# The first group's x1 turned by TensorE in its first layer, and the mask copies and warm-up matmuls placed anew

## The chip, the cores and the metric

One core of a Trainium2 chip runs the kernel. The metric is device time in microseconds (us). The kernel before takes 446.29 us, the median of three runs (445.64 to 446.54).

## What is computed

```python
w = weights[conditions]                        # one 64 x 64 matrix per batch
x = x + einsum('bct,bcd->bdt', x, w)           # x is 64 batches x 64 x 512
q, k, v = x Wq^T, x Wk^T, x Wv^T               # 16 heads of 32
q = q * min(precision, 4)                      # per batch
scores = where(causal, q k^T / sqrt(32), min)
x = x + (softmax(scores) v) Wo^T
```

Everything is fp32. The result of the first line is called x1 below.

## The kernel before

The 64 batches are worked in 8 groups of 8 batches, which are 512 rows of 512 features. A group's x1 is four tiles (`p` = 0 to 3) of 128 rows (two batches) x 512 features. The projections contract over features, so they need x1 with its features on the partitions: `x1T`, kept as two tensors, `x1T_h` (rounded to fp32r) and `x1T_l` (the rest), and each weight likewise turned and split into `_h` and `_l`. A product is then three matmuls, low x high, high x low and high x high, over four chunks of 128 features.

The first layer is `half_layer(a)` (L770 and on): four fp32 matmuls with the condition weights `w_sb` (identity added, so that x is added for nothing) as the stationary operand and x as the moving one, giving the natural x1 of tiles 2a and 2a+1 in the PSUM tile `score`. Its last matmul adds 1 to `layer_full`.

For all groups but the first, x1 is turned by VectorE in blocks of 32 x 32 (`turn_x1`) and by sixteen DMAs on SyncE's queue (`move_turned`). For the first group, TensorE does it: `x1_copy` (ScalarE) and `x1_copy_0` (VectorE) bring x1 from `score` to SBUF, `transpose_x1_0` turns it into the two banks of the PSUM tile `av`, and `x1T_high_0` (ScalarE) and `x1T_low_0` (VectorE) split it.

The order on each engine is written out by hand, with semaphores between the engines. TensorE starts with warm-up matmuls on an identity, turns the first piece of Wq, does the first layer and the transposes of x1, and then `first_section`: `first_q` in two halves (the first q projection, by 256 rows), and in turn a transposed piece of a weight (`transpose_weight`, 4 transposes) and a projection of 12 matmuls, `q1`, `k0`, `k1`, `q2`, scores of the first half, `q3`, the first layer of group 1, `k2`, `k3`, `v0` and so on. `k3` needs the last piece of Wk split (`wkT_h` by ScalarE, then `wkT_l` by VectorE). `v0` needs all four chunks of Wv split.

Wv takes another way: it is turned by VectorE in blocks (`turn_wv`), moved by sixteen DMAs (`move_wv`, L227) into the place of `attnT_h`, and split by `wv_hi` on ScalarE and `wv_lo` on VectorE.

SyncE's queue is strictly in order. In the first section it is:

```python
sp.wait_ge(layer_full, 2)
load_x(1)
load_w(1, W1_SP, [w_loaded] * GB)
sp.dma_start(raw["wo"], w_chunks["wo"]).then_inc(raw_loaded["wo"], 16)
move_wv()
```

`layer_full` = 2 means that both halves of the first layer have read x. GpSimd's queue has the same wait ahead of its four condition weights of group 1. On ScalarE, `first_section` has in order: two pieces of Wk, k0, a piece of Wq, k1, a piece of Wq, a piece of Wk, four `wv_hi`, four `x1_copy` of group 1, the last piece of Wk, the first exponentials. VectorE has the additions of the identity to `w_sb` (`add_eye_0`, `add_eye`), the low parts, the scaling of q, and the softmax's mask, maximum and sum.

Before the first layer VectorE makes `eye` (two copies of `ident`) and `mask` (two copies of `tri`, which GpSimd makes), then `add_eye_0(0)`.

Of the kernel before, what the change touches and what calls it, by code (L numbers as in the profile page):

```python
# [16 lines left out]
def cond_attention_kernel(nc, x, cond_index, precision, cond_w, wq, wk, wv, wo, out):  # L17
# [66 lines left out]
    with ExitStack() as ctx:  # L84
# [51 lines left out]
        def bank_of(sec, f):  # L136
            b = sec.bank(f)
            return (work, av)[b // 2][:, b % 2, :]

# [218 lines left out]
        def _(act):  # L358
# [21 lines left out]
            def x1T_high_0(p):  # L380
                act.wait_ge(x1_0_full, p + 1)
                copy(x1T_h[:, :, p * P:(p + 1) * P], av[:, p % 2, :].rearrange("q (c t) -> q c t", c=C)
                     ).then_inc(x1T_high, 1)
# [42 lines left out]
            def first_section(sec):  # L426
                weight_high(sec, "wk", 0)
                weight_high(sec, "wk", 1)
# [54 lines left out]
            x1_copy(0, 0, 0)  # L483
            x1T_high_0(0)
            x1T_high_0(1)
            x1_copy(0, 0, 2)
# [10 lines left out]
        def _(dve):  # L497
# [12 lines left out]
            def x1T_low_0(p):  # L510
                dve.wait_ge(x1T_high, p + 1)
                nc.vector.tensor_tensor(x1T_l[:, :, p * P:(p + 1) * P],
                                        av[:, p % 2, :].rearrange("q (c t) -> q c t", c=C),
# [108 lines left out]
            def first_section(sec):  # L622
                q_scale(sec, 0)
                turn_wv(0)
# [7 lines left out]
                weight_low(sec, "wq", 3)  # L632
                add_eye(1)
                q_scale(sec, 2)
                mask_scores(0, 0)
# [87 lines left out]
            dve.wait_ge(tri_ready, 1)  # L723
            nc.vector.tensor_copy(mask[0:HALF, :], tri[0:HALF, 0:HALF]).then_inc(mask_ready, 1)
            nc.vector.tensor_copy(mask[HALF:P, :], tri[HALF:P, HALF:P]).then_inc(mask_ready, 1)
# [3 lines left out]
            add_eye_0(1)  # L729
            x1_copy_0(1)  # L730
            x1T_low_0(0)
            x1T_low_0(1)
            x1_copy_0(3)
            x1T_low_0(2)
            x1T_low_0(3)
# [3 lines left out]
            dve.wait_ge(mask_ready, 2)  # L739
# [11 lines left out]
        def _(pe):  # L751
# [27 lines left out]
            def first_layer_0(a):  # L779
                pe.wait_ge(w_0_ready, a + 1)  # L780
                pe.wait_ge(x0_loaded[a], 32)
                half_layer(a)
# [10 lines left out]

            def transpose_x1_0(p):

                pe.wait_ge(x1_0_copied if p % 2 else x1_copied, p // 2 + 1)
                if p >= 2:
                    pe.wait_ge(x1T_low, p - 1)
                for c in range(C):
                    last = nc.tensor.transpose(av[:, p % 2, c * P:(c + 1) * P], gens[0][:, p, c * P:(c + 1) * P],  # L800
                                               ident[:, :])
                last.then_inc(x1_0_full, 1)
# [239 lines left out]
```

## Time and profile before

| | |
|---|---|
| median of 3 runs | 446.29 us (445.64 to 446.54) |
| the profiled execution | 445.32 us, span 443.6 us |
| TensorE (PE) busy | 435.1 us, 98% of the span |
| VectorE (DVE) busy | 282.9 us, 64% |
| ScalarE (ACT) busy | 129.5 us, 29% |
| GpSimd (POOL) busy | 129.9 us, 29% |

A row of the trace names the engine, the line of the kernel, the operation, and output<-input by the program's names, with the partitions x elements of each; the `x` before a number is a count of instructions. PEld is TensorE's loading of weights. An engine with a q behind it (SPq, ACTq) is the part of it that issues DMAs. Times are us from the start of the span, and [idle before <-releaser] is the engine's wait ahead of the row. The chain of waits goes back from the last instruction to what released each.

### The profile page before, as it was taken

How to read it: one execution, taken by the hardware profiler on the slowest of the kernel's cores; microseconds unless marked ns; L12 is line 12 of the kernel's file. 1: busy time of each engine (PE TensorE's matmuls, PEld its weight loads, DVE VectorE, ACT ScalarE, POOL GpSimd, SP SyncE). 2: the span in 40 equal slices, each digit the busy share in tenths (PEclk: the TensorE clock that was granted, in tenths of full speed). 3: DMA queues.
4: the chain of work that ended last, by engine and by line, in shares of the span. 5: the costliest groups of instructions: out<-in, count | busy, mean ns of one | idle time of the engine just before them, and what ended most of it. 6: DMA issues, size and time to landing. Idle time of an engine off the chain costs nothing.

```text
span 443.6 us, 13487 instructions
## 1 busy us (share of the span) xinstructions
PE 435.1 (98%) x5876; PEld 349.7 (79%) x5876; DVE 282.9 (64%) x354; ACT 129.5 (29%) x207; POOL 129.9 (29%) x80
## 2 busy tenths in 40 slices
PE   7899999999999999999999999999999999999997
PEld 6787776888878888788887888788887788888876
DVE  2739995588537865378635885468844686457742
ACT  2327353134132331324113340313413232123300
POOL 3103450165003630056200670017500463015600
PEclk9999999999999999999999999999999999999999
DMA  6964422433233332414324241243320313200242
GB/s 188 313 184 104 110 47 52 105 79 93 84 85 67 94 117 72 100 41 105 106 50 103 61 114 72 49 108 88 105 79 20 80 39 98 74 3 1 73 121 95
DMA packets 40059, 39.70 MB, mean 89 GB/s; under 512 B 9042, under 2 KB 25794, under 8 KB 40002
## 3 DMA queue, kind: packets, MB, share of 16 engines
q1 hardware_dynamic: 39106, 37.90, 32.4%
q8 instruction: 46, 0.75, 0.7%
q10 hardware_dynamic: 672, 0.84, 0.7%
q0 software_dynamic: 224, 0.12, 0.1%
q14 instruction: 11, 0.09, 0.1%
HBM read 13.66 MB, written 8.39 MB: 50 GB/s over the span
## 4 chain that ended last, share of the span: by engine, by line
PE 91%; DVE 3%; POOL 1%; ACT 1%; DMA 1%; ACTq 1%; issue 1%; DVEq 0%
PE work L811 54%; PE work L852 19%; PE score L894 5%; PE av L911 5%; PE score L774 3%; PE av L811 2%; DMA w_sb<-in_L_cond_weights_dram 1%; POOL prob L339 1%; PE work L824 1%; ACT x L372 1%; DVE rowmax L584 1%; DVE turned_x L552 1%; DVE prob L577 1%; POOL prob L334 0%; DVE wvT_l L525 0%
## 5 line engine op out<-in xcount | busy, mean ns | idle before, releaser
L334 POOL TENSOR_TENSOR prob<-prob,rowmax 128x1024 f32<-128x1024 f32 x32 | 61.4, 1920 | 249.2 <-DVE rowmax L584 249.2
L339 POOL TENSOR_TENSOR prob<-prob,rowinv 128x1024 f32<-128x1024 f32 x32 | 62.9, 1965 | 28.6 <-DVE rowinv L590 28.5
L588 DVE TENSOR_REDUCE rowsum<-prob 128x16 f32<-128x1024 f32 x32 | 39.0, 1218 | 22.6 <-ACT prob L418 22.6
L811 PE MATMUL work<-wvT_h,x1T_l 128*128 128x512 f32 x124 | 49.3, 398 | 0.2 <-DVE wvT_l L525 0.2
L577 DVE TENSOR_TENSOR prob<-score,mask 128x1024 f32<-128x1024 f32 x32 | 38.6, 1210 | 16.4 <-PE score L894 16.4
L372 ACT ACTIVATE KT<-work 128x512 f32<-128x512 f32 x30 | 17.9, 598 | 104.6 <-PE work L811 104.0
L811 PE MATMUL work<-wvT_h,x1T_h 128*128 128x512 f32 x124 | 48.4, 390 | 0.0
L811 PE MATMUL work<-wvT_l,x1T_h 128*128 128x512 f32 x124 | 48.3, 390 | 0.0
L811 PE MATMUL work<-x1T_h,wqT_l 128*128 128x512 f32 x116 | 47.5, 410 | 0.3 <-DVE x1T_l L557 0.3
L811 PE MATMUL work<-x1T_h,wkT_l 128*128 128x512 f32 x120 | 47.0, 392 | 0.0
L811 PE MATMUL work<-x1T_l,wkT_h 128*128 128x512 f32 x120 | 46.7, 389 | 0.0
L811 PE MATMUL work<-x1T_h,wkT_h 128*128 128x512 f32 x120 | 46.7, 389 | 0.0
L418 ACT ACTIVATE prob<-prob 128x1024 f32<-128x1024 f32 x32 | 33.9, 1059 | 43.8 <-POOL prob L334 43.8
L811 PE MATMUL work<-x1T_h,wqT_h 128*128 128x512 f32 x116 | 45.4, 391 | 0.0
L811 PE MATMUL work<-x1T_l,wqT_h 128*128 128x512 f32 x116 | 45.3, 390 | 0.0
L852 PE MATMUL work<-woT_h,attnT_l 128*128 128x512 f32 x112 | 43.7, 390 | 0.0
L852 PE MATMUL work<-woT_l,attnT_h 128*128 128x512 f32 x112 | 43.6, 389 | 0.0
L852 PE MATMUL work<-woT_h,attnT_h 128*128 128x512 f32 x112 | 43.6, 389 | 0.0
L565 DVE TENSOR_TENSOR QT<-work,beta 128x512 f32<-128x512 f32 x30 | 20.6, 688 | 35.6 <-PE work L811 35.5
L596 DVE STREAM_TRANSPOSE probT<-prob 128x1024 f32<-128x1024 f32 x32 | 39.2, 1227 | 6.2 <-PE av L911 5.3
L584 DVE TENSOR_REDUCE rowmax<-prob 128x16 f32<-128x1024 f32 x32 | 38.9, 1217 | 0.8
L603 DVE TENSOR_TENSOR attnT_l<-av,attnT_h 128x512 fp32r<-128x512 f32 x28 | 17.8, 675 | 31.9 <-ACT attnT_h L372 31.9
(124 smaller groups left out, 679.4 us busy)
## 6 DMA issues: line engine op xcount, KB each, us to landing
probT<-probT SPq DMA_DIRECT2D x64, 128.0 KB, 2.3
out_dram<-x SPq DMA_DIRECT2D x31, 256.0 KB, 2.0
x_sb<-in_x_dram SPq DMA_DIRECT2D x30, 256.0 KB, 4.5
x1T<-turned_x SPq DMA_DIRECT2D x112, 64.0 KB
prob<-in_L_cond_Wk_dram SPq DMA_DIRECT2D x2, 512.0 KB, 7.2
x<-in_L_cond_Wv_dram SPq DMA_DIRECT2D x1, 1024.0 KB, 7.2
x<-in_L_cond_Wo_dram SPq DMA_DIRECT2D x1, 1024.0 KB, 6.2
attnT_h<-V SPq DMA_DIRECT2D x16, 64.0 KB, 2.6
```

Of the source, the lines that this page charges most:

```text
L334: nc.gpsimd.tensor_tensor(prob[:, c], prob[:, c], broadcast(rowmax, c), ALU.subtract).then_inc(shifted, 1)
L339: nc.gpsimd.tensor_tensor(prob[:, c], prob[:, c], broadcast(rowinv, c), ALU.mult).then_inc(normed, 1)
L372: return nc.scalar.activation(o, i, ACT.Copy)
L418: nc.scalar.activation(prob[:, c], prob[:, c], ACT.Exp, scale=INV_SQRT).then_inc(exped, 1)
L577: nc.vector.tensor_tensor(prob[:, c].rearrange("q (r p) k -> q r p k", r=R), score[:, :, n * 256:(n + 1) * 256].rearrange("q r (p k) -> q ...
L584: nc.vector.reduce_max(rowmax[:, c, :], prob[:, c], AX_X).then_inc(maxed, 1)
L588: nc.vector.reduce_sum(rowsum[:, c, :], prob[:, c], AX_X).then_inc(summed, 1)
L596: nc.vector.transpose(probT[:, c % 2, 1:3, :].rearrange("q h (s k) -> q h s k", k=B32), prob[:, c].rearrange("q s (h k) -> q h s k", h=2)) ...
L811: last = nc.tensor.matmul(bank, left[a](c), right[b](c), start=(n == 0), stop=(n == 3 * C - 1))
L852: last = nc.tensor.matmul(bank, a[:, c, p * P:(p + 1) * P], w[:, c, :], start=(c == 0 and a is low), stop=(c == C - 1 and w is wT_h["wo"] ...
L894: last = nc.tensor.matmul(score[b2 * HALF:(b2 + 1) * HALF, r, (c % 2 * PAIRS + p) * S:(c % 2 * PAIRS + p + 1) * S], QT[r * HD:(r + 1) * HD ...
L911: last = nc.tensor.matmul(av[r * HD:(r + 1) * HD, b2, (c % 2 * PAIRS + p) * S:(c % 2 * PAIRS + p + 1) * S], V[b2 * HALF:(b2 + 1) * HALF, p ...
```

## The change

The first group's `x1T` comes straight out of the first layer. `turned_layer_0(a)` takes x as the stationary operand (64 partitions x 128 features) and the condition weights as the moving one (64 columns), so that each of 16 small matmuls gives a 128 x 64 piece of x1T. Half 0 goes into `av`, half 1 into banks 2 and 3 of `score` (`x1T_bank_0`). The transposes are gone. The natural x1, which the residual needs at the end of the group, is still made by `half_layer`: half 0 between the two turned halves, half 1 after both halves of `first_q`, behind the transposes of `wq1` and `wk0`. The copies of x1 are moved behind the splits accordingly. The copies of the mask move from the front of VectorE to the place ahead of the second addition of the identity, and the warm-up matmuls are 10 and 16 of 32 x 64 outputs in place of 6 and 8 of 128 x 128.

```diff
--- before.py
+++ after.py
@@ -136,6 +136,10 @@
         def bank_of(sec, f):
             b = sec.bank(f)
             return (work, av)[b // 2][:, b % 2, :]
+
+        def x1T_bank_0(p):
+
+            return (av, score)[p // 2][:, p // 2 * 2 + p % 2, :]
 
         full = [sem(f"full{b}") for b in range(BANKS)]
         emptied = [sem(f"emptied{b}") for b in range(BANKS)]
@@ -378,8 +382,8 @@
                      bank_of(sec, f).rearrange("q (c e) -> q c e", c=C)).then_inc(high_done, 1)
 
             def x1T_high_0(p):
-                act.wait_ge(x1_0_full, p + 1)
-                copy(x1T_h[:, :, p * P:(p + 1) * P], av[:, p % 2, :].rearrange("q (c t) -> q c t", c=C)
+                act.wait_ge(x1_0_full, p // 2 + 1)
+                copy(x1T_h[:, :, p * P:(p + 1) * P], x1T_bank_0(p).rearrange("q (c t) -> q c t", c=C)
                      ).then_inc(x1T_high, 1)
 
             def wv_hi(c):
@@ -425,6 +429,7 @@
 
             def first_section(sec):
                 weight_high(sec, "wk", 0)
+                x1_copy(0, 0, 2)
                 weight_high(sec, "wk", 1)
                 k_copy(sec, 0)
                 weight_high(sec, "wq", 2)
@@ -480,10 +485,9 @@
                         x1T_hi(g + 1, c)
 
             weight_high(section_first, "wq", 0)
-            x1_copy(0, 0, 0)
             x1T_high_0(0)
             x1T_high_0(1)
-            x1_copy(0, 0, 2)
+            x1_copy(0, 0, 0)
             x1T_high_0(2)
             x1T_high_0(3)
             weight_high(section_first, "wq", 1)
@@ -510,7 +514,7 @@
             def x1T_low_0(p):
                 dve.wait_ge(x1T_high, p + 1)
                 nc.vector.tensor_tensor(x1T_l[:, :, p * P:(p + 1) * P],
-                                        av[:, p % 2, :].rearrange("q (c t) -> q c t", c=C),
+                                        x1T_bank_0(p).rearrange("q (c t) -> q c t", c=C),
                                         x1T_h[:, :, p * P:(p + 1) * P].bitcast(F32), ALU.subtract
                                         ).then_inc(x1T_low, 1)
 
@@ -621,6 +625,7 @@
 
             def first_section(sec):
                 q_scale(sec, 0)
+                x1_copy_0(3)
                 turn_wv(0)
                 weight_low(sec, "wk", 0)
                 turn_wv(1)
@@ -630,8 +635,12 @@
                 weight_low(sec, "wk", 1)
                 weight_low(sec, "wq", 2)
                 weight_low(sec, "wq", 3)
+                dve.wait_ge(tri_ready, 1)
+                nc.vector.tensor_copy(mask[0:HALF, :], tri[0:HALF, 0:HALF]).then_inc(mask_ready, 1)
+                nc.vector.tensor_copy(mask[HALF:P, :], tri[HALF:P, HALF:P]).then_inc(mask_ready, 1)
                 add_eye(1)
                 q_scale(sec, 2)
+                dve.wait_ge(mask_ready, 2)
                 mask_scores(0, 0)
                 mask_scores(0, 1)
                 weight_low(sec, "wk", 2)
@@ -720,23 +729,16 @@
             dve.wait_ge(ident_ready, 1)
             nc.vector.tensor_copy(eye[0:HALF, :], ident[0:HALF, 0:HALF]).then_inc(eye_ready, 1)
             nc.vector.tensor_copy(eye[HALF:P, :], ident[HALF:P, HALF:P]).then_inc(eye_ready, 1)
-            dve.wait_ge(tri_ready, 1)
-            nc.vector.tensor_copy(mask[0:HALF, :], tri[0:HALF, 0:HALF]).then_inc(mask_ready, 1)
-            nc.vector.tensor_copy(mask[HALF:P, :], tri[HALF:P, HALF:P]).then_inc(mask_ready, 1)
             dve.wait_ge(eye_ready, 2)
             add_eye_0(0)
             weight_low(section_first, "wq", 0)
             add_eye_0(1)
+            for p in range(PAIRS):
+                x1T_low_0(p)
             x1_copy_0(1)
-            x1T_low_0(0)
-            x1T_low_0(1)
-            x1_copy_0(3)
-            x1T_low_0(2)
-            x1T_low_0(3)
             weight_low(section_first, "wq", 1)
             dve.wait_ge(beta_loaded, 16)
             nc.vector.tensor_scalar(beta[:, :], beta[:, :], BETA_MAX, None, ALU.min).then_inc(beta_ready, 1)
-            dve.wait_ge(mask_ready, 2)
             dve.wait_ge(beta_ready, 1)
             first_section(section_first)
             with dve.Fori(1, G - GENS, GENS) as g:
@@ -776,10 +778,17 @@
                                                 x_sb[h * HALF:(h + 1) * HALF, a, m, :], start=True, stop=True)
                 last.then_inc(layer_full, 1)
 
-            def first_layer_0(a):
+            def turned_layer_0(a):
+
                 pe.wait_ge(w_0_ready, a + 1)
                 pe.wait_ge(x0_loaded[a], 32)
-                half_layer(a)
+                for m in range(2):
+                    for c in range(C):
+                        for h in range(2):
+                            last = nc.tensor.matmul(x1T_bank_0(2 * a + h)[:, c * P + m * HALF:c * P + (m + 1) * HALF],
+                                                    x_sb[h * HALF:(h + 1) * HALF, a, m, c * P:(c + 1) * P],
+                                                    w_sb[h * HALF:(h + 1) * HALF, a, m, :], start=True, stop=True)
+                last.then_inc(x1_0_full, 1)
 
             def first_layer(g):
                 pe.wait_ge(w_ready, g)
@@ -790,16 +799,6 @@
                     pe.wait_ge(masked, (g - 1) * C)
                 half_layer(0)
                 half_layer(1)
-
-            def transpose_x1_0(p):
-
-                pe.wait_ge(x1_0_copied if p % 2 else x1_copied, p // 2 + 1)
-                if p >= 2:
-                    pe.wait_ge(x1T_low, p - 1)
-                for c in range(C):
-                    last = nc.tensor.transpose(av[:, p % 2, c * P:(c + 1) * P], gens[0][:, p, c * P:(c + 1) * P],
-                                               ident[:, :])
-                last.then_inc(x1_0_full, 1)
 
             def product(sec, f, left, right, ready=None):
                 bank = start_fill(sec, f)
@@ -923,8 +922,10 @@
             def first_section(sec):
                 first_q(sec, 0)
                 transpose_weight(sec, "wq", 1)
+                transpose_weight(sec, "wk", 0)
                 first_q(sec, 1)
-                transpose_weight(sec, "wk", 0)
+
+                half_layer(1)
                 project_T(sec, "q", 1)
                 transpose_weight(sec, "wk", 1)
                 project_T(sec, "k", 0)
@@ -993,18 +994,15 @@
             def warm_up(n):
 
                 for _ in range(n):
-                    nc.tensor.matmul(av[:, 0, 0:P], ident[:, :], ident[:, :], start=True, stop=True)
+                    nc.tensor.matmul(av[0:B32, 0, 0:HALF], ident[:, 0:B32], ident[:, 0:HALF], start=True, stop=True)
 
             pe.wait_ge(ident_ready, 1)
-            warm_up(6)
+            warm_up(10)
             transpose_weight(section_first, "wq", 0)
-            warm_up(8)
-            first_layer_0(0)
-            transpose_x1_0(0)
-            transpose_x1_0(1)
-            first_layer_0(1)
-            transpose_x1_0(2)
-            transpose_x1_0(3)
+            warm_up(16)
+            turned_layer_0(0)
+            half_layer(0)
+            turned_layer_0(1)
             first_section(section_first)
             for g in range(1, G - 1):
                 section(steady(g))
```

## Rows read from the trace of the kernel before

**Rows 1.** Stretches of the span, TensorE: length, busy us (instructions), granted clock, DMA share, GB/s

```profile
0.00:10.54 10.54, 7.40 (x41) 1.00 0.68 178
16.79:44.97 28.18, 27.97 (x272) 1.00 0.65 160
44.97:61.58 16.61, 16.08 (x316) 1.00 0.41 95
61.58:443.60 382.02, 378.66 (x5212) 1.00 0.29 77
```

**Rows 2.** Chain of waits, 0 to 62 us: start, us, what

```profile
6.33 4.21 DMA w_sb<-in_L_cond_weights_dram
...
10.73 0.29 DVE w_sb L535
...
17.04 1.43 PE work L824 x12
...
18.46 0.44 PE av L767 x4
...
36.38 1.06 PE score L774 x8
...
37.46 2.07 ACT x L372 x4
...
40.05 0.69 DVE wkT_l L501
...
40.74 2.40 DVE turned_x L552 x4
```

**Rows 3.** Timeline, TensorE: start, us, instruction, count, wait before

```profile
1.66 2.93 PE L996 MATMUL av<-ident 128*128 128x128 f32 x12 [1.66 <-POOL ident L316]
...
5.23 2.67 PE L996 MATMUL av<-ident 128*128 128x128 f32 x16
...
12.27 1.09 PE L774 MATMUL score<-x_sb,w_sb 64*64 64x512 f32 x8
...
41.43 0.39 PE L811 MATMUL av<-x1T_h,wkT_l 128*128 128x512 f32 x1
...
44.97 0.50 PE L811 MATMUL work<-wvT_h,x1T_l 128*128 128x512 f32 x1 [0.21 <-DVE wvT_l L525]
...
59.71 1.58 PE L911 MATMUL av<-probT,V 64*32 64x64 f32 x128 [0.23 <-DVE woT_l L501]
```

**Rows 4.** Timeline, ScalarE

```profile
14.77 1.09 ACT L372 ACTIVATE x1T_h<-av 128x512 fp32r<-128x512 f32 x2 [0.75 <-PE av L800]
...
35.23 2.19 ACT L372 ACTIVATE wvT_h<-attnT_h 128x512 fp32r<-128x512 f32 x4 [0.99 <-DMA attnT_h<-V]
```

**Rows 5.** Timeline, SyncE's queue

```profile
13.47 2.60 SPq L215 DMA_DIRECT2D x_sb<-in_x_dram  x4
...
21.15 0.59 SPq L271 DMA_DIRECT2D x<-in_L_cond_Wo_dram  x1
...
22.31 10.64 SPq L227 DMA_DIRECT2D attnT_h<-V  x16
```

**Rows 6.** Waits of SyncE's queue, 0 to 60 us: total, times, longest

```profile
SPq L227 <- DVE V L520: 0.6, 1, 0.6
```

**Rows 7.** DMA issues of 32 to 33 and 7.2 to 7.7 us: KB, us to landing

```profile
attnT_h<-V SPq DMA_DIRECT2D x2, 64.0 KB, 2.7
...
prob<-in_L_cond_Wk_dram SPq DMA_DIRECT2D x1, 512.0 KB, 5.0
```

**Rows 8.** Weight loads by shape, 59 to 61.5 and 31 to 33.1 us: busy, mean ns, idle

```profile
L911 PEld LDWEIGHTS av<-probT,V 64*32 64x32 f32 x128 | 1.4, 105 | 0.6 <-issue 0.6
...
L894 PEld LDWEIGHTS score<-KT,QT 32*64 32x64 f32 x128 | 1.7, 130 | 0.4 <-issue 0.4
```

**Rows 9.** Timeline, VectorE

```profile
8.32 0.29 DVE L535 TENSOR_TENSOR w_sb<-w_sb,eye 128x128 f32<-128x128 f32 x1
...
29.23 0.69 DVE L501 TENSOR_TENSOR wqT_l<-work,wqT_h 128x512 fp32r<-128x512 f32 x1 [2.52 <-ACT wqT_h L372]
```

## The prediction

> **What bounds the kernel now.** I read the page first, then the busy shares by stretch, then the chain of waits of the first 62 us, the timelines of the engines around it, and last SyncE's queue. TensorE is busy for 27.97 of 28.18 us from 16.79 to 44.97 us, for 16.08 of 16.61 us up to 61.58 us and for 378.66 of 382.02 us after that [rows 1]. So it has no room to catch up: a microsecond lost ahead of about 62 us is lost at the end, and only 0.5 us of idle time could soak something up before that. A microsecond won at the start is kept only if no other engine becomes the last to arrive in the first section.
>
> That is the point to look at. TensorE's one wait between 16.79 and 44.97 us is the 0.21 us just ahead of the first value projection (`v0`, at 44.97), released by VectorE's `wvT_l` [rows 3]. It is short, but it shows that a second chain arrives at the same moment. That chain starts where the last DMA of the turned Wv lands: ScalarE copies `wvT_h` four times, 35.23 to 37.42 [rows 4], and from 37.46 the next group's x1 four times (2.07 us), then `wkT_h`; from 40.05 VectorE makes `wkT_l` (0.69) and four turns of x1 (2.40) [rows 2], and then the last three `wvT_l`, the last of which releases `v0`. From 35.23 to 44.97 that is 9.74 us with no hole. The x1 copies also need the first half of group 1's matmuls, which end at 36.38 + 1.06 = 37.44 [rows 2], so the DMA side and TensorE's side are level at 37.46, to 0.04 us. Whatever makes the Wv DMAs later makes `v0` later.
>
> The Wv DMAs hang on SyncE's queue, which is in order: it waits for `layer_full` = 2, issues four loads of x (from 13.47), four condition weights, Wo (21.15 to 21.74), then sixteen moves of Wv (22.31 to 32.95) [rows 5]. Ahead of the moves it waits 0.6 us for VectorE's turned Wv [rows 6]. An issue takes 0.66 us (10.64 / 16), so the last one begins near 32.3 and, at 2.7 us from issue to landing [rows 7], lands at 35.0. Nothing there is limited by bandwidth; it is a row of issues.
>
> **The change, part by part.**
>
> *x1T straight from TensorE.* Removed are 16 transposes behind four copies. Added are 2 x 16 matmuls with x as the stationary operand, in two row halves. An fp32 matmul shows in the trace as two pairs of load and matmul (the four of `half_layer` are x8 [rows 3]), so one `turned_layer_0` is 32 pairs, whose loads take 32 x 128 = 4096 columns. No row of before has this shape. The nearest is the attention product, also in two row halves: 128 loads of 32 columns, 4096 columns, are busy for 1.4 us [rows 8], and its matmuls for 1.58 us [rows 3]. The score product, in four row groups, loads 128 x 64 = 8192 columns in 1.7 us [rows 8]: twice the row groups, twice the columns, nearly the same time. So loads of different row groups run side by side, and I take 1.58 us. The lower bound is `half_layer`, over the same x: 1.06 us [rows 2]. The upper bound is one pair after another, at the 0.11 us of a weight transpose (0.44 / 4 [rows 2]): 3.5 us.
>
> The Trainium skill, page "TensorE: Matmul & The Clock Gate", section "LDWEIGHTS (loading the stationary operand)", speaks against the swap: a load is paid by its columns, whatever its rows, at columns / 1.2 ns. By that, 32 loads of 128 columns one by one make an estimated 3.4 us, and two side by side 1.7 us. The trace's attention product agrees with the second; the first is a rival below.
>
> When does it start? The second half waits for the condition weights of batches 4 to 7. Their last DMA lands at 6.33 + 4.21 = 10.54, and VectorE's addition ends at 11.02 [rows 2]. No issue ahead of it is moved, so this stays. Before, TensorE stood in the transposes of the first half and began the second at 12.27, ending at 13.36 [rows 3]. Now `turned_layer_0(1)` begins at 11.07 and ends at 12.65. The first half is no limit: VectorE's first addition, at 8.32 behind the mask copies [rows 9], can only come earlier, and 0.3 + 1.58 + 1.06 us behind 8.3 is 11.2 at the latest.
>
> From there: ScalarE's last two `x1T_h` take 1.09 us [rows 4], 12.69 to 13.78, and VectorE's last `x1T_l` ends 0.04 + 0.69 later, 14.5 (a split of this size takes 0.69 [rows 2]). The first two `x1T_l` stand behind the addition that ends at 11.02 and are done at 12.3, before 12.65. TensorE runs `first_q` half 0 (1.43), `wq1` (0.44), `wk0` (0.44), `first_q` half 1 (1.43) [rows 2], with boundaries at 12.65, 14.08, 14.52, 14.96 and 16.39. The `x1T_l` at 14.5 is hidden behind the transposes of `wk0`. Those need Wk, issued before 7.7 us and 5.0 us in landing [rows 7]: there by 12.7. Then comes `half_layer(1)`, 1.06, to 17.45, and `q1` starts. In the chain of before `q1` starts at 18.46 + 0.44 = 18.90 [rows 2]. **Gain on TensorE at `q1`: 1.45 us.**
>
> *The natural x1 made later.* `half_layer(1)` is what raises `layer_full` to 2. Before: 13.36. After: 17.45, **4.09 us later**, since it now stands behind both halves of `first_q` and two transposed weights. On that count wait SyncE's whole queue, GpSimd's four condition weights, and two copies of x1. On SyncE the four x loads, four weights and Wo are 8.27 us of issues (13.47 to 21.74 [rows 5]) that move as a block. The moves of Wv could have begun at 21.74 but for their own wait, so they now begin at 21.74 + 4.09 = 25.83, not 22.31: **3.5 us later**. VectorE's turned Wv is ready by then (22.3 before, and about the same now: one x1 copy of 0.6 us stands ahead of it, behind a `q0` that is done 1.4 us sooner). All sixteen move along, and `wvT_h` begins at 38.75 in place of 35.23. Behind it in ScalarE's order stand the x1 copies, `wkT_h` and the rest, unchanged, 9.74 us, so `v0` starts at 48.5 instead of 44.97. TensorE, 1.45 us ahead, reaches `k3` at 41.43 - 1.45 = 40.0 [rows 3] and waits for `wkT_l` until 40.74 + 3.5 = 44.2: 4.2 us. From `k3` to the wait at `v0` are 3.33 us, so there it waits another 1.0. GpSimd's four weights are used at 36.38 [rows 2]: 4 us later costs nothing.
>
> *Mask copies.* Two VectorE copies leave the front, where they hold up only the first addition, for a place where VectorE has holes of 2.5 us [rows 9]: 0. Without the hole it is at most two splits, 1.4 us, ahead of a score product at 31 us; a gain is excluded, as the second addition waits for its DMA.
>
> *Warm-up.* 6 and 8 wide matmuls become 10 and 16 narrow ones. Before, 12 pairs take 2.93 us, 0.24 each with their tail, and the next 16 take 2.67, 0.17 each [rows 3]: slow spacing first, faster later, though the granted clock is shown as 1.00, the 2.4 GHz level, from 0 to 10.54 us as later [rows 1]. With half the streamed columns I take 0.12, and half of that once fast: 20 pairs to 4.1, transposes to 5.2, 32 pairs by 9.0 even if all are slow, and near 8 if not. The first addition is done at 8.6 at the latest, and 9.0 + 1.58 + 1.06 = 11.6 is the worst at fast matmuls. Between 0 and, at the full 0.24 each, 3 us of delay; I take 0.
>
> **The sum.** `v0` moves by +3.5 us, and the later stages give back 0.5 us at best [rows 1], which I leave out, as the engines that end those waits move along. The profiled execution was 445.32 us (span 443.6 and 1.72 around it) and becomes 448.8. The median of the runs, 446.29, is 0.97 us above that execution, so the forecast is **449.8 us**. With the turned half at 1.06 us, `first_q` begins at 12.3, `layer_full` comes at 17.1 and the time is 449.5; at 3.5 us it comes at 19.4, and the time is 451.7.
>
> **Rivals.**
> - *The gain stays.* If the moves of Wv could be issued faster than 0.66 us each, or their lateness stopped in the first section, the time is 446.29 - 1.45 = 444.8. For it: TensorE is the bottleneck by its share, and its wait at `v0` is only 0.21 us. Against it: the tie at 37.46 and SyncE's only 0.6 us of slack. It holds only if the moves' start slips by less than that.
> - *The stationary x is dear.* Loads of 128 columns go one by one: 3.5 us for the turned half, `layer_full` 6.0 us later, 451.7.
> - *The clock.* Narrow warm-ups leave TensorE at slow spacing, so that the turned half and the first `first_q` half take double, +3.0 us. Or the new wait of 4.2 us ahead of `k3` brings it back: `k3` (2.7 us) doubled, less the 1.0 us wait that it covers, +1.7. That gives 451.5 to 452.8. No row of before has so long an idle stretch, so nothing excludes it.
> - *It meets in the middle.* If the engines close up by 2.6 us or more, the result is within 0.9 us of before. I see no hole in the 9.74 us from which it could come.
>
> **How the numbers follow.** Forecast 0.62; gain stays 0.08; dear loads 0.11; clock 0.14; middle 0.05. The likeliest gives 449.8. The range runs from 448.0 (0.5 us soaked up, 0.3 for a short turned half, 1.0 for the spread of execution and runs) to 452.2, which takes in the dear loads and most of the clock. Less than 0.2% (0.9 us) can't be told from no change. Faster by over 0.2% has 0.08, within it 0.05, slower 0.87.
>
> **What would show it.** In the profile after: 32 pairs of the turned half in about 1.6 us from 11.1; `q1` about 1.4 us earlier; SyncE's first x load near 17.5, its moves of Wv from 25.8; `wvT_h` near 38.7, released by the DMA; TensorE idle ahead of `k3` (about 4 us) and `v0` (about 1 us), and as busy as before from there on. I'm wrong if SyncE's x loads start by 14 us, if the chain no longer passes through `wvT_h`, or if TensorE's matmuls ahead of 20 us take twice their time.

## The result and the profile after

The changed kernel takes 450.11 us (median of 4 runs, 449.07 to 450.68). The kernel before, run beside it, takes 445.97 us (4 runs, 444.74 to 446.54). The ratio is 1.0095, 95% interval 1.0074 to 1.0116: slower by about 4.1 us. The forecast was 449.8, within 448.0 to 452.2. The profiled execution took 449.07 us, with a span of 447.4 us, against 445.32 and 443.6: 3.75 us more.

TensorE's timeline of the changed kernel around the first layer; the columns are start, duration, engine, line, operation, operands, count, and the wait ahead:

```profile
1.66 2.34 PE L997 MATMUL av<-ident 128*32 128x64 f32 x20 [1.66 <-POOL ident L320]
3.93 1.12 PE L769 MATMUL work<-ident,prob 128*128 128x128 f32 x4
4.98 2.11 PE L997 MATMUL av<-ident 128*32 128x64 f32 x32
7.96 2.00 PE L788 MATMUL av<-w_sb,x_sb 64*128 64x64 f32 x32 [0.88 <-DVE w_sb L539]
9.90 1.09 PE L776 MATMUL score<-x_sb,w_sb 64*64 64x512 f32 x8
10.98 2.00 PE L788 MATMUL score<-w_sb,x_sb 64*128 64x64 f32 x32
...
16.83 1.09 PE L776 MATMUL score<-x_sb,w_sb 64*64 64x512 f32 x8
17.85 0.50 PE L810 MATMUL av<-x1T_h,wqT_l 128*128 128x512 f32 x1
```

The second turned half starts at 10.98 and takes 2.00 us. The second natural half comes at 16.83, where before it was 12.27 [rows 3]. `q1` starts at 17.85, 0.8 us earlier than in the trace of before, where its first matmul is

```profile
18.66 0.48 PE L811 MATMUL av<-x1T_h,wqT_l 128*128 128x512 f32 x1
```

TensorE alone is ahead at this point. SyncE's queue shows what that cost (the same columns):

```profile
18.03 2.60 SPq L219 DMA_DIRECT2D x_sb<-in_x_dram  x4
21.41 4.27 SPq L204 DMA_DIRECT2D w_sb<-in_L_cond_weights_dram  x4
25.73 0.59 SPq L275 DMA_DIRECT2D x<-in_L_cond_Wo_dram  x1
26.36 12.74 SPq L231 DMA_DIRECT2D attnT_h<-V  x16
```

Against [rows 5] the whole block has slipped by 4.56 us, the moves of Wv by 4.05 us, and the sixteen issues take 12.74 us and not 10.64. The chain of waits now runs through that queue, where before it ran through TensorE (start, duration, what):

```profile
16.90 1.06 PE score L776 x8
18.03 0.65 SPq L219
...
26.36 1.48 SPq L231
27.88 0.98 SPq L231
...
32.80 1.78 SPq L231
...
38.49 2.00 DMA attnT_h<-V
40.51 2.19 ACT wvT_h L376 x4
42.70 1.94 ACT x L376 x4
44.64 0.50 ACT wkT_h L376
45.16 0.70 DVE wkT_l L505
...
45.91 4.78 PE av L810 x12
```

Three of the sixteen issues are long, 1.48, 0.98 and 1.78 us against 0.60 for the others. ScalarE's `wvT_h` starts at 40.51, not 35.23 [rows 4]. `k3` starts at 45.91, behind the one large wait of TensorE after its start (who waited for whom: us in total, times, longest):

```profile
PE av L810 <- DVE wkT_l L505: 5.1, 1, 5.1
```

The twelve matmuls of `k3` take 4.78 us, and the stretches say why (length, busy us (count), granted clock, DMA share, GB/s):

```profile
42.00:44.00 2.00, 0.00 (x0) 0.71 1.00 229
44.00:46.00 2.00, 0.09 (x1) 0.50 0.54 125
46.00:48.00 2.00, 2.00 (x5) 0.50 0.01 4
48.00:50.00 2.00, 2.00 (x6) 0.58 0.13 31
50.00:52.00 2.00, 2.00 (x12) 1.00 0.43 100
```

TensorE has been idle since 40.83; the granted clock goes from 1.00 (2.4 GHz) to 0.50 (1.2 GHz) near 43 us and comes back near 49.7 us, with `k3` running since 45.91. `v0` starts at 50.87 instead of 44.97 [rows 3], 5.9 us later:

```profile
50.87 0.48 PE L810 MATMUL work<-wvT_h,x1T_l 128*128 128x512 f32 x1
```

VectorE had its last `wvT_l` done at 48.17 + 1.85 = 50.02, so the last 0.85 us are those of the slow `k3`:

```profile
48.17 1.85 DVE L529 TENSOR_TENSOR wvT_l<-attnT_h,wvT_h 128x512 fp32r<-128x512 f32 x3
```

The attention product starts at 65.36 instead of 59.71 [rows 3].

So at the end of the first section the changed kernel is 5.6 us behind, and the whole execution ends only 3.75 us behind. A table below finds 1.8 of the 1.9 us between the two.

### The profile page after: what moved, and what is told of

It is laid out like the page before. It is cut to its first block, busy times and chain, and to the rows that moved or that the text cites. A ratio compares the mean times of both kernels' runs of the same rounds, so it can differ in the third digit from the quotient of the medians.

```text
span 447.4 us, 13630 instructions
## 1 busy us (share of the span) xinstructions
PE 436.7 (98%) x5948; PEld 351.2 (78%) x5948; DVE 282.0 (63%) x354; ACT 128.9 (29%) x207; POOL 129.5 (29%) x80
## 4 chain that ended last, share of the span: by engine, by line
PE 88%; SPq 4%; DVE 2%; ACT 2%; DMA 1%; issue 1%; POOL 1%; ACTq 1%; DVEq 0%
PE work L810 53%; PE work L851 19%; PE score L893 5%; PE av L910 5%; PE score L776 3%; SPq L231 3%; PE av L810 1%; PE work L823 1%; DMA w_sb<-in_L_cond_weights_dram 1%; SPq L219 1%; DVE rowmax L588 1%; SPq L204 1%; DVE prob L581 1%; ACT wvT_h L376 0%; PE av L788 0%
## 5 line engine op out<-in xcount | busy, mean ns | idle before, releaser
L581 DVE TENSOR_TENSOR prob<-score,mask 128x1024 f32<-128x1024 f32 x32 | 38.6, 1210 | 16.5 <-PE score L893 16.5
```

The source lines that it names most:

```text
L581: nc.vector.tensor_tensor(prob[:, c].rearrange("q (r p) k -> q r p k", r=R), score[:, :, n * 256:(n + 1) * 256].rearrange("q r (p k) -> q ...
```

## The experiments

All ran beside the kernel before, whose median was 445.46 us for the first four rows of the table, 445.2 us for the next three and 445.23 us for the last three. The ratios are the recorded ones; they aren't the quotients of these medians. "Mean clock" is the granted clock of TensorE over an execution: 0.992 stands for about 7 us at 0.50, 0.996 for about half of that. The four executions of the changed kernel all show 0.992. Of the 80 executions of the kernel before, three have a mean clock under 0.997.

| label | median us (n) | ratio to before, 95% | executions with a mean clock under 0.997 |
|---|---|---|---|
| b_sp_late | 449.83 (6) | 1.0086 (1.0060 to 1.0112) | 6 of 6 |
| a_wo_late | 448.54 (11) | 1.0054 (1.0035 to 1.0074) | 10 of 11 |
| a_moves_split | 448.35 (12) | 1.0048 (1.0021 to 1.0075) | 8 of 12 |
| a_half_first | 445.35 (12) | 1.0010 (0.9986 to 1.0034) | 4 of 12 |
| a_filled | 448.93 (6) | 1.0070 (1.0044 to 1.0097) | 0 of 6 |
| b_warm_small | 444.07 (11) | 0.9969 (0.9955 to 0.9982) | 0 of 11 |
| c_split_wide | 446.12 (12) | 1.0009 (0.9984 to 1.0034) | 9 of 12 |
| b_warm_14 | 447.77 (12) | 1.0047 (1.0025 to 1.0069) | 6 of 12 |
| b_masks_late | 446.25 (12) | 1.0018 (0.9997 to 1.0039) | 7 of 12 |
| c_front_filled | 445.64 (12) | 1.0001 (0.9986 to 1.0016) | 0 of 12 |

### SyncE's queue late, nothing else (b_sp_late)

```diff
                     sp.wait_ge(layer_full, 2)
+                    sp.wait_ge(full[section_first.bank("q0")], section_first.filled("q0"))
                     load_x(1)
```

> The kernel before with one wait added: SyncE's queue starts group 1's loads only when q0 is full (about 18.2 us) and not at 13.4. TensorE, ScalarE, VectorE and the warm-up are as before. Theory (late SyncE queue): the Wv moves start near 26.5 instead of 22.3 and run into the same stretches of waiting among the issues, ScalarE's wvT_h starts near 40.5, k3 waits about 3.5 us (TensorE is 0.8 us later than in the changed kernel), v0 starts at 50 to 51, and the time is that of the changed kernel, 449.5 to 450.5. Rival (the loss is in TensorE's own added work or in its warm-up): this kernel has none of it and stays within 0.5 us of 446.0.

It takes 449.83 us. From its trace, TensorE's timeline at `k3` and `v0`:

```profile
45.29 0.50 PE L812 MATMUL av<-x1T_h,wkT_l 128*128 128x512 f32 x1 [3.92 <-DVE wkT_l L502]
...
50.09 0.48 PE L812 MATMUL work<-wvT_h,x1T_l 128*128 128x512 f32 x1
```

SyncE's first load is issued at 18.58, `wvT_h` starts at 39.89, TensorE waits 3.92 us, and the clock falls there as well, from about 45.7 to 49.1 us. A late SyncE queue alone costs 4.4 us, with no turned layer, no moved matmul and the old warm-up in it. The rival that put the loss into TensorE's own work is out. The two kernels aren't slow by the same sum, though: the changed one is another 0.8 us behind at `v0` (50.87 against 50.09), and makes it up later, as the table of the warm-ups below shows.

### The natural half first (a_half_first)

```diff
-            return (av, score)[p // 2][:, p // 2 * 2 + p % 2, :]
+            return av[:, p % 2, :]
...
             half_layer(0)
+            pe.wait_ge(w_0_ready, 2)
+            pe.wait_ge(x0_loaded[1], 32)
+            half_layer(1)
+            pe.wait_ge(x1T_low, 2)
             turned_layer_0(1)
...
                 transpose_weight(sec, "wq", 1)
-                transpose_weight(sec, "wk", 0)
                 first_q(sec, 1)
-
-                half_layer(1)
+                transpose_weight(sec, "wk", 0)
...
                     sp.wait_ge(layer_full, 2)
+                    sp.wait_ge(x1_0_full, 2)
```

GpSimd's wait for the same count gets the same addition.

> The changed kernel with the natural x1 of tiles 2 and 3 made ahead of their turned x1 (which then goes into the two banks of av again), so that SyncE's and GpSimd's loads may start when the second turned half has read x and the weights, near 14.1 us, not at 18.0. Theory: the moves of Wv start near 22.4 with no long issues, wvT_h near 35.3, no wait at k3, clock 1.00; v0 is then bound by the Wv side as in before, 45.0, and the time is 445.6 to 446.3, no change against before. Rival (the turned layer itself costs): it has both turned halves in full and would stay at 448 or more.

It takes 445.35 us, no change against before, with all 32 small matmuls of both turned halves in it. Its SyncE queue starts at 14.23, the moves at 22.71:

```profile
14.23 2.60 SPq L219 DMA_DIRECT2D x_sb<-in_x_dram  x4
17.61 4.26 SPq L204 DMA_DIRECT2D w_sb<-in_L_cond_weights_dram  x4
21.91 0.75 SPq L276 DMA_DIRECT2D x<-in_L_cond_Wo_dram  x1
22.71 11.98 SPq L231 DMA_DIRECT2D attnT_h<-V  x16
```

`v0` starts at 45.69, 0.7 us later than before. With the same turned layer, bringing the queue 3.8 us forward removes the loss: the place of the natural half is the cause, not the turning. The moves took 11.98 us, though, not the 10.64 that I had counted on ("no long issues" missed), and `k3` waited 0.68 us. The kernel also has the new warm-up, which alone gives 444.07 us (b_warm_small); measured from there, 1.3 us of loss are left, and four of its twelve executions have a low clock.

### Wo behind the moves (a_wo_late), and six moves on ScalarE (a_moves_split, a_split_look)

```diff
                     load_w(1, W1_SP, [w_loaded] * GB)
+                    move_wv()
                     sp.dma_start(raw["wo"], w_chunks["wo"]).then_inc(raw_loaded["wo"], 16)
-                    move_wv()
```

> The changed kernel with one issue moved: Wo is loaded behind the sixteen moves of Wv and not ahead of them. Theory: the moves start 0.6 us earlier (25.7) and lose their two long issues (2.1 us together), wvT_h starts near 37.9 instead of 40.5, k3 waits 2.5 us instead of 5.1, the clock stays at 1.00, and v0 starts at 47.5 instead of 50.9: time 446.8 to 447.6. If the long issues have another cause than the 1 MB of Wo ahead of them, only the 0.6 us come back, the clock falls as before, and the time is near 449.5.

It takes 448.54 us: neither of the two. In its trace the sixteen issues still take 11.97 us with no Wo ahead of them, so the 1 MB is not what makes some of them long. What does is open: across the traces the sixteen took 10.44 to 12.74 us, with Wo ahead of both the shortest and the longest. In this execution the second half's condition weights also came 0.6 us later (VectorE's addition at 11.23, against 10.63), which took up what moving Wo had won: the moves start at 26.34, as in the changed kernel at 26.36. `wvT_h` starts at 39.76, TensorE waits 3.87 us, the clock falls all the same, and `v0` starts at 50.98.

In a_moves_split Wo is behind the moves too, SyncE issues the first ten of them and ScalarE the last six:

```diff
+    SP_MOVES = 10
...
                 weight_high(sec, "wq", 3)
+                act.wait_ge(wv_turned, C)
+                for n in range(SP_MOVES, R * R):
+                    k, i = n // R, n % R
+                    act.dma_start(moved_wv[k * B32:(k + 1) * B32, :, i * P:(i + 1) * P],
+                                  turned_wv[i * B32:(i + 1) * B32, k:R * C:R, :, :].rearrange("q c p b -> q c (p b)")
+                                  ).then_inc(wv_moved, 16)
                 weight_high(sec, "wk", 2)
```

> As the one with Wo behind the moves, and the last six of the sixteen moves are issued by ScalarE's queue, in its idle time behind the fourth piece of Wq. Theory: the last move lands near 35, wvT_h starts by 35.2 as in before, ScalarE's x1 copies wait for TensorE again, no wait at k3, clock 1.00, v0 at 44.2: TensorE's 0.8 us gain at q1 is kept, time 445.0 to 445.4, a little faster than before. Rival (the loss has a part that doesn't hang on Wv): the time stays above 447.

> The kernel with split moves once more, for its trace: if this execution has a mean clock of 0.992, the stretches of the granted clock show whether it's low in the first 15 us (narrow warm-ups), around 40 us (a wait ahead of k3), or elsewhere. If it's at 1.00, it repeats the trace at hand: span near 442.

The profiled execution has no wait at `k3` and took 443.84 us, less than expected, although `wvT_h` (35.98, not 35.2) and `v0` (45.55, not 44.2) came later than expected; the stops in the table of the warm-ups below are gone in it. The second look took 445.4 us with `v0` at 46.48, its condition weights late (the addition at 12.19). The median is 448.35 us, and the executions fall into two kinds: the four with a mean clock of 0.999 or 1.00 took 443.84 to 446.00 us, the eight below that (six at 0.992, two at 0.996) 447.13 to 449.66. By its median the rival came true: part of the loss doesn't hang on Wv. In the traces the lateness of Wv is repaired, and something else lowers the clock in most executions.

### The wait ahead of k3 filled (a_filled)

```diff
                 project_T(sec, "k", 2)
+                pe.wait_ge(emptied[sec.bank("k3")], sec.before("k3"))
+                for _ in range(20):
+                    nc.tensor.matmul(av[:, 0, 0:P], ident[:, :], ident[:, :], start=True, stop=True)
                 project_T(sec, "k", 3)
```

> The changed kernel with 20 matmuls of the identity (results are overwritten) put ahead of k3, where TensorE waits 5.1 us, so that it isn't idle there. SyncE, Wv and k3's release are untouched. Theory (the wait itself costs about 4.4 us at v0, and the fall of the granted clock to 0.50 that it brings costs another 0.9 us): k3 starts at 45.9 as in the changed kernel but at full clock, takes 2.75 us and not 4.8, v0 starts at 50.0 and not 50.9, waiting for wvT_l; mean clock 1.00, time 448.9 to 449.3. Rival (the fall of the clock comes from the narrow warm-ups or the turned layer at the start, and not from this wait): the mean clock stays at 0.992 and the time at 450.

448.93 us, and a mean clock of 0.999 or 1.00 in all six executions. `k3` starts as late as before and runs at full speed, and TensorE then waits for the Wv chain:

```profile
46.19 0.50 PE L810 MATMUL av<-x1T_h,wkT_l 128*128 128x512 f32 x1 [0.23 <-DVE wkT_l L505]
50.37 0.50 PE L810 MATMUL work<-wvT_h,x1T_l 128*128 128x512 f32 x1 [0.72 <-DVE wvT_l L529]
```

With the wait filled, the clock stays up, as theory had it. By the ratios (1.0070 against 1.0095) the fall is worth 0.25%, 1.1 us, with intervals that overlap. The rest is the lateness itself.

### Where else the clock falls (c_split_wide, c_front_filled)

c_split_wide is a_moves_split with the warm-up of before; c_front_filled is a_moves_split with six wide matmuls ahead of the second turned half:

```diff
-            warm_up(10)
+            warm_up(6)
...
-            warm_up(16)
+            warm_up(8)
```

```diff
             half_layer(0)
+            for _ in range(6):
+                nc.tensor.matmul(work[:, 1, 0:P], ident[:, :], ident[:, :], start=True, stop=True)
             turned_layer_0(1)
```

> The changed kernel with Wo behind the moves, six of the moves on ScalarE's queue, and the warm-up of before (6 and 8 wide matmuls). If the narrow warm-ups are what lowers the clock in some executions, every execution has a mean clock of 1.00 and the time is 444.0 to 445.0, faster than before by about 0.2%. If it's something else (the turned layer with its small matmuls, or the short waits of the first section), about half of the executions are again at 0.992 and near 449.

> The kernel with split moves, and six wide matmuls of the identity (results are overwritten) between the natural half 0 and the second turned half, where TensorE waits 1 to 2 us for the condition weights. In the trace of the same kernel with the wide warm-up the granted clock fell to 0.50 from 12.7 to 19.2 us behind such a wait. Theory (the idle time there, behind the small matmuls of the turned half, lowers the clock in about half of the executions and costs 2 to 4 us): mean clock 1.00 in nearly all executions and a median of 444.0 to 445.0. Rival (the clock falls for another reason, in the first section): half of the executions again at 0.992 and a median above 447.

c_split_wide: 446.12 us, which is neither of the two times expected, and nine of twelve executions low (three at 0.992, six at 0.996). So the clock falls without the narrow warm-up; whether that makes the fall longer is open, as a_moves_split has six at 0.992. The three executions at 1.00 took 442.78 to 443.75 us, some 2 us less than before. Most of that is not the turned layer's: the stops in the table of the warm-ups below are gone in this kernel, and b_warm_small, which has lost them too, takes 444.07 us. The trace shows the place of the fall:

```profile
10.05 1.09 PE L787 MATMUL score<-x_sb,w_sb 64*64 64x512 f32 x8
12.96 3.68 PE L799 MATMUL score<-w_sb,x_sb 64*128 64x64 f32 x32 [1.81 <-DVE w_sb L550]
```

```profile
10.00:12.00 2.00, 1.14 (x12) 1.00 0.78 263
12.00:14.00 2.00, 1.04 (x10) 0.67 1.05 409
14.00:16.00 2.00, 2.00 (x23) 0.50 1.05 395
16.00:18.00 2.00, 2.00 (x12) 0.50 0.91 332
18.00:20.00 2.00, 2.00 (x13) 0.62 0.12 41
20.00:22.00 2.00, 2.00 (x20) 1.00 0.00 0
```

The first half is done early, TensorE stands 1.81 us for the condition weights, and the clock is at 0.50 from about 12.7 to 19 us: the turned half takes 3.68 us and not 2.00. In c_front_filled, where that gap is filled, all twelve executions are at 0.999 or 1.00, with a median of 445.64 us and a range of 1.7 us, against 5.8 us without the filling. So the fall in these kernels hangs on what stands at this place, and the rival falls. It isn't shown that the idle time alone does it, as the filling also puts wide matmuls between the small ones, and a_rows_apart below has a fall with no idle time ahead of it. The median missed the 444.0 to 445.0. That the filling holds up a half whose weights come early would explain it, but is not shown: in the trace the addition starts at 11.85 and the filling ends as the weights are ready.

### The parts beside it (b_warm_small, b_warm_14, b_masks_late)

b_warm_small is the kernel before with the narrow warm-up, 10 and 16; b_warm_14 has the narrow ones as 6 and 8; b_masks_late has the mask copies moved as in the change.

```diff
-                    nc.tensor.matmul(av[:, 0, 0:P], ident[:, :], ident[:, :], start=True, stop=True)
+                    nc.tensor.matmul(av[0:B32, 0, 0:HALF], ident[:, 0:B32], ident[:, 0:HALF], start=True, stop=True)
...
-            warm_up(6)
+            warm_up(10)
...
-            warm_up(8)
+            warm_up(16)
```

b_masks_late:

```diff
                 weight_low(sec, "wq", 3)
+                dve.wait_ge(tri_ready, 1)
+                nc.vector.tensor_copy(mask[0:HALF, :], tri[0:HALF, 0:HALF]).then_inc(mask_ready, 1)
+                nc.vector.tensor_copy(mask[HALF:P, :], tri[HALF:P, HALF:P]).then_inc(mask_ready, 1)
                 add_eye(1)
...
-            dve.wait_ge(tri_ready, 1)
-            nc.vector.tensor_copy(mask[0:HALF, :], tri[0:HALF, 0:HALF]).then_inc(mask_ready, 1)
-            nc.vector.tensor_copy(mask[HALF:P, :], tri[HALF:P, HALF:P]).then_inc(mask_ready, 1)
             dve.wait_ge(eye_ready, 2)
...
```

The wait for `mask_ready` moves with them, to the place ahead of the first `mask_scores`.

> The kernel before with only its warm-up changed: 10 and 16 narrow matmuls for 6 and 8 wide ones. Theory (they cost nothing, the wait ahead of k3 is what lowers the clock): mean clock 1.000 and 445.3 to 446.0. Rival (in the first round two kernels with no long wait of TensorE, the one with split moves and the one with the natural half first, had in 7 and 3 of 12 executions a mean clock of 0.992 and 3.5 to 5 us more; the narrow warm-ups leave the clock low at the start in some executions): here too some executions show 0.992 and near 449.

> The kernel before with narrow warm-up matmuls but as many as before, 6 and 8, so that TensorE's program has no instruction more. The kernel with 10 and 16 narrow ones took 444.07 us against 445.2, with v0 at the same 44.98 us: its gain lies behind 62 us, where TensorE in the trace of before stands still twice without a releaser (about 1.2 us in the first layer of group 2 at 75 us, 0.6 us ahead of the last out projections at 429 us). Theory (those stops hang on where in the program's length the instructions fall, since 24 pairs more have moved everything behind them): with 14 pairs as before the stops come back and the time is 445.0 to 445.7. Rival (narrow matmuls do something else that lasts, for example less load at the start): 444.0 as with 26.

> The kernel before with only the two mask copies moved to the place that they have in the changed kernel. Theory: the first addition of the identity starts at 7.3 to 7.7 and not at 8.3, TensorE's first half starts 0.7 us earlier, but the second half waits for its condition weights at 10.5 as before, so q1 and v0 start within 0.1 us of before: 445.0 to 445.8, no change. If the first group's chain hung on the first half, it would be up to 0.7 us faster.

b_warm_small: 444.07 us, ratio 0.9969, **faster than both kernels**, and all executions at a mean clock of 1.00. That is below both of the times expected. Yet its `v0` starts at 44.98, as before. The gain lies behind. Starts of two attention products, from the timelines, and the end of the span:

| kernel | warm-up matmuls | second to third attention | last attention to the end |
|---|---|---|---|
| before | 6 + 8 | 72.64 to 113.70: 41.06 | 427.70 to 443.6: 15.9 |
| b_sp_late | 6 + 8 | 40.80 | 16.5 |
| b_masks_late | 6 + 8 | 41.11 | 16.4 |
| b_warm_14 | 6 + 8 | 40.78 | 16.1 |
| b_warm_small | 10 + 16 | 39.76 | 15.3 |
| changed | 10 + 16 | 78.30 to 118.08: 39.78 | 432.06 to 447.4: 15.3 |
| a_filled | 10 + 16 | 39.86 | 15.3 |
| a_half_first | 10 + 16 | 39.97 | 15.3 |
| c_front_filled | 10 + 16 | 39.84 | 15.3 |
| c_split_wide | 6 + 8 | 39.99 | 15.3 |

The four kernels whose TensorE program is as long as that of before lose 0.8 to 1.3 us between these two attention products, and 0.6 to 1.1 us behind the last one. The others don't. The pages count 5876 TensorE matmul records in each of the four, and 5900 to 5988 in the others; c_split_wide has the wide warm-up and 5924, and no such stop. In the trace of before one such stop is TensorE's weight load at 76.14, inside a run of independent matmuls, with no semaphore behind it:

```profile
76.14 0.20 PEld L774 LDWEIGHTS score<-x_sb,w_sb 64*64 64x64 f32 x4 [1.03 <-issue]
```

b_warm_14 has narrow matmuls and still has the stops, so it is not their size. That the place of the instructions in the program decides fits all of it; what in the chip makes the stop (fetching instructions is a candidate) no run here shows. Shorter stops of this kind occur elsewhere too (0.3 us in b_warm_small near 197 us), which is why its median gains 1.1 us and not 1.8.

b_warm_14 took 447.77 us, outside both expectations, for another reason: with 14 narrow matmuls ahead of it, the first layer ran slowly in its trace:

```profile
4.90 1.92 PE L996 MATMUL av<-ident 128*32 128x64 f32 x16
8.69 1.99 PE L774 MATMUL score<-x_sb,w_sb 64*64 64x512 f32 x8 [1.87 <-DVE w_sb L535]
```

The natural half takes 1.99 us against 1.09, the first `first_q` half is slow too, and `v0` starts at 48.78. The granted clock of these stretches is shown as 1.00 all the same. The trace's first record of the clock is at 20.20 us here (at 4.85 to 7.28 us in the others that have records), and ahead of its first record the column shows 1.00. So the mean clock does not count a slow start either.

b_masks_late: 446.25 us, above the 445.0 to 445.8 expected; by the ratio, 1.0018 (0.9997 to 1.0039), it isn't told from no change. But seven of twelve executions have a low mean clock and take 446.2 to 448.9 us, the other five 444.77 to 445.68, where before had three low ones in 80. Its trace has the gap as well: the first half done early, then TensorE idle for 2.29 us, and the clock at 0.50:

```profile
7.62 1.09 PE L774 MATMUL score<-x_sb,w_sb 64*64 64x512 f32 x8
9.43 0.66 PE L800 MATMUL av<-ident,x 128*128 128x128 f32 x4 [0.72 <-ACT x L372]
12.38 0.78 PE L800 MATMUL av<-ident,x 128*128 128x128 f32 x4 [2.29 <-DVE x L508]
```

The wait there is for VectorE, which stands for the second half's condition weights (its addition at 11.43). In the four traces with the mask copies in front, that addition starts between 10.73 and 10.81 us; in the ten with the copies moved, between 10.58 and 12.61. Whether moving the copies brings this spread or chance does is open.

### The order of the small matmuls (a_rows_apart)

```diff
-                for m in range(2):
-                    for c in range(C):
-                        for h in range(2):
+                for h in range(2):
+                    for m in range(2):
+                        for c in range(C):
```

> The changed kernel with the 16 matmuls of a turned half in another order: the eight of one row half, then the eight of the other, not alternating. Theory (weight loads of different row halves run side by side, which is why 32 pairs take 2.0 us, 0.06 each, and not the 0.11 of pairs in one row half): the turned half takes 3.4 to 3.6 us. Rival (loads don't overlap between row halves, and the time is set by something else, such as the rate at which pairs are issued): 2.0 us as before.

452.52 us in its one execution. The turned half:

```profile
11.67 3.39 PE L788 MATMUL score<-w_sb,x_sb 64*128 64x64 f32 x32
```

3.39 us against 2.00: the weight loads of the two row halves run side by side when they alternate. A rate of issue that would be the same for both orders is not the limit. In one row half a pair takes 3.39 / 32 = 0.106 us. The Trainium skill, page "TensorE: Matmul & The Clock Gate", section "LDWEIGHTS (loading the stationary operand)", gives columns / 1.2 ns, by which a load of 128 columns takes an estimated 0.107 us, and the trace agrees. Alternating, a pair takes 0.0625 us, more than half of 0.106, so the loads overlap only in part, or something else sets the pace there.

The same trace has a fall of the clock that no wait explains (length, busy us (count), granted clock, DMA share, GB/s):

```profile
12.00:14.00 2.00, 2.00 (x23) 1.00 1.05 406
14.00:16.00 2.00, 2.00 (x15) 0.82 1.05 396
```

TensorE has had no idle time since 7.33 us (6.8 us of that are the small matmuls of the two turned halves), and the clock is at 0.50 from about 15.3 to 18.7 us. So a gap ahead of the second turned half is not needed for the fall.

## Why the prediction held, and where it did not

The range held, the sign was right, and so was the path to the loss: the natural half behind `first_q` holds up SyncE's queue, the Wv moves come late, and TensorE waits at `k3`. b_sp_late and a_half_first show it from both sides. The closeness of 449.8 to 450.11 is partly luck, since two terms were missed in opposite directions.

- *Turned half.* 1.58 us expected from the attention product, 2.00 measured. Side-by-side loading held (a_rows_apart), its price was too low by 0.42 us. The chain from there was longer by another 0.2, nearly all of it in `first_q` half 0 (1.62 for 1.43), and the start earlier by 0.1. `layer_full` reached 2 at 17.96, not 17.45, and the gain at `q1` in the chain was 18.90 - 17.96 = 0.9 us, not 1.45.
- *Start of the second turned half.* 11.07 expected, 10.98 in this trace. But "this stays" was wrong in general: the addition ahead of it starts between 10.58 and 12.61 us in the traces. Before, the transposes hid this up to 12.27. The change took the cover away.
- *SyncE's block.* 25.83 expected for the moves, 26.36 measured. The block itself was right to 0.1 us. The sixteen issues took 12.74 us, not 10.64; this 2.1 us was not foreseen and its cause is open.
- *From `wvT_h` to `v0`.* 9.74 us held until the clock came into it: `wkT_l` at 40.51 + 5.4 = 45.9, against 40.74 - 35.23 = 5.5. The wait at `k3` was 5.1, not 4.2. VectorE was ready for `v0` at 50.02. The 1.0 us wait forecast ahead of `v0` did not come, as the slow `k3` covered it; in a_filled, where `k3` is fast, it is 0.72.
- *The clock.* It was put as a rival, with 0.14 and +1.7 us for `k3`. By the mean clock it happened in each of the four executions; in the trace it cost `k3` 2.0 us (4.78 against the 2.75 or so of before), of which 0.85 reached `v0`. It should have stood in the sum. That there is a second place, ahead of the second turned half, was not foreseen at all.
- *Warm-up, taken at 0.* Missed: 24 pairs more remove two stops of TensorE worth 1.8 us in these traces. This is what brings +5.6 us at the end of the first section down to +3.75. The later stages were said to have 0.5 us to give at best, because I read only the idle time in [rows 1], and a stop between matmuls is shown there mostly as busy (of the 1.03 us at 76.14, 0.15 us show as idle).
- *Masks, taken at 0.* The path was read rightly, but the earlier first half opens a gap; around it the clock fell in the trace of b_masks_late, and seven of its twelve executions have a low mean clock.

So the cause of the loss was right and the first section's size wrong (5.6 us against 3.5), and most of that miss was covered by a gain in a step that I had priced at nothing.

## What to carry to other kernels

When matmuls are moved later on the busiest engine, ask first which count they raise and which in-order queue stands behind it: here 0.8 us won on TensorE was paid for with 4 us on a DMA queue that had 0.6 us of slack. Move the reader of a buffer early if its reload feeds a long chain, even at the price of a later start elsewhere. And time a warm-up or a filler by the gap it has to bridge: making the step ahead of a DMA wait faster only widens the gap, and in b_masks_late the executions with a low clock took 446.2 to 448.9 us, against 444.77 to 445.68 for the others.

## What the runs showed that I had not expected

- The granted clock fell to 0.50 around gaps of TensorE of only 1.8 and 2.3 us (c_split_wide, b_masks_late), and in a_rows_apart behind small matmuls with no gap. It falls in some executions and not in others of the same kernel; with six wide matmuls in the gap, in none of twelve.
- The clock column can show 1.00 while matmuls run at half speed: in b_warm_14 both natural halves, at 8.69 and 13.28 us, take 1.99 us against 1.09. The record of the clock begins at 20.20 us there. Ahead of it the spacing of the matmuls is to be read, not the column.
- The mean clock of an execution sorts the times of one kernel: in a_moves_split 443.8 to 446.0 us at 0.999 and above, 447.1 to 449.7 below. Without it the median of twelve hides two kernels in one.
- A warm-up of 26 narrow matmuls in place of 14 wide ones, 24 pairs more that do nothing, makes the kernel before 0.3% faster (0.9969, 0.9955 to 0.9982).
